# V and Y4 of a Newton-Schulz square root from one product of 256 columns per matrix, where there were two of 128

## The chip, the cores and the metric

The kernel runs on the 8 cores of one Trainium2 chip. Each core does 128 of the 1024 matrices, with no traffic between cores. The metric is the device time in microseconds of the slowest core for one execution.

## The reference, cut to what matters

```python
x = x + _L0_conv_ref(_gn(x))          # x: 32 x 32 x 128 x 128, float32
# _gn: per pair of matrices (2 channels of 32, 16 groups) subtract the mean, divide by sqrt(var + 1e-5)
normA = jnp.sqrt(jnp.sum(A2 * A2, axis=(1, 2)))
Y = A2 / normA[:, None, None]; Z = I
for _ in range(5):                    # NUM_ITER
    T = 0.5 * (3.0 * I - jnp.matmul(Z, Y))
    Y = jnp.matmul(Y, T)
    Z = jnp.matmul(T, Z)
sA = Y * jnp.sqrt(normA)[:, None, None]
```

All five iterations are carried out in float32 on 128 x 128 matrices. The kernel has folded them into ten products per matrix.

## The kernel before, in words

A core's 128 matrices are worked in 8 steps (STEPS) of 16 matrices. A step has 4 batches of 4 matrices (BATCH_MATS); a batch fills one PSUM bank (4 x 128 columns of float32), and the ten products are called by batch: `aa`, `pp1`, `y2`, `w2`, `ww`, `pp2`, `v`, `y4`, `w4`, `y5`. Each is four matmuls of 128 x 128 by 128 columns. The compiler makes two records (one weight load and one matmul each) of every float32 matmul, and one of a transpose.

What a batch goes through: TensorE makes AA (`aa`), VectorE makes P of it (`p_from_banks`), P squared (`pp1`) becomes Z (`z_from_banks`), Z times A gives Y2 (`y2`), which ScalarE copies out of PSUM (`y2_copy`, L740) into `y2_t`; `w2` gives W (`w_copy`, L746). W is needed transposed as well: in step 0 TensorE does it (`wt`), in steps 1 to 7 VectorE transposes the squares of 32 x 32 (`transpose_w`, L1248), the DMA queue of SyncE moves twelve of the squares (`move_w`) and ScalarE the four on the diagonal (`w_square`, L773) into `w_t`. `ww` and `pp2` give Q (`q_from_banks`). Then `v` is Q with W transposed, `y4` is Q with Y2, both with Q as the stationary operand. ScalarE copies V (`v_copy`, L756) and Y4 (`y4_copy`, L762) out. `w4` (V, Q) gives T5 through VectorE (`t5_from_banks`), which is written over Q, and `y5` (Y4, T5) gives the result. `y5_scaled` (L768) scales it into `y2_t`, and GpSimd adds x (`x_plus_y5`, L535) in place in `x_sb`, from where SyncE stores it (`store`). In the last step VectorE does the last two (`out_from_banks`).

`x_sb` has SLOTS = 5 slots of a step each. `load(s, b)` brings x; a load into a used slot waits until the four stores of the step before in it have landed. `load_t(s, b)` brings x transposed into one of two `a_t`. `statistics` (L1085) and the small products `mean` and `sq` give mean and norm; `make_a_n` (L720) and `make_a_t` (L732) scale. These small chains are cut for step 0 into three (FIRST_PARTS: batch 0, batch 1, batches 2 and 3), and then one for each step.

GpSimd also adds multiples of the unit matrix (`a_shift`, `w_shift`, L496, and the diagonal squares, L508).

Every engine runs its calls in one order written out in the code, in order, with waits on semaphores. The order of TensorE and the PSUM bank of each product stand in the table of `turns()`; an entry is (kind, step, batch, bank). A product waits until its bank's earlier content has been copied out (`claim`). All ten kinds of product go through `products`, L1782; the transposes of step 0, 1 and 7 go through L1777, the `mean` product is L1768, `sq` is L1773, and `keep_warm` (L1872) issues transposes of the unit matrix that nobody reads.

## Time and profile before

| what | us |
|---|---|
| device time, median of 2 runs (331.92 to 332.43) | 332.17 |
| the profiled execution's own time | 332.04 |
| its span on its slowest core, core 6 | 329.4 |
| spans of the eight cores | 324.7 to 329.4 |
| TensorE busy in the span | 316.2 (96%) |
| ScalarE busy | 231.4 (70%) |
| VectorE busy | 217.3 (66%) |
| GpSimd busy | 176.6 (54%) |

The span runs from the first to the last instruction of a core; 2.6 us of the profiled execution lie outside it. PE is TensorE's matmul side, PEld its weight loads, DVE is VectorE, ACT ScalarE, POOL GpSimd, SP SyncE with its DMA queue. PEclk is the granted clock of TensorE as a share of its full 2.4 GHz.

### The profile page before, as it was taken

The page shows a single profiled execution, that of the slowest core. Times are in us where ns is not written, and L with a number is a line of the kernel's source. Part 1 is how long each engine was busy: PE and PEld are TensorE (multiplying, and loading weights), DVE is VectorE, ACT ScalarE, POOL GpSimd, SP SyncE. Part 2 cuts the span into 40 slices and gives each one's busy share as a digit, 9 for nine tenths or more (in the row PEclk, how much of TensorE's full clock was granted, in tenths as well). Part 3 has the DMA queues.
Part 4 walks back from the last instruction along what each step waited for, and adds up shares of the span by engine and source line. Part 5 has one row for each costly group of instructions (what it writes and reads, how often), then busy time and mean ns, then how long its engine had stood idle before and what let it go on. Part 6 is the DMA issues. An engine that isn't in the chain of part 4 may idle for free.

```text
span 329.4 us, 9599 instructions; the slowest of 8 cores (324.7 to 329.4 us)
## 1 busy us (share of the span) xinstructions
PE 316.2 (96%) x2729; PEld 311.4 (95%) x2729; DVE 217.3 (66%) x531; ACT 231.4 (70%) x556; POOL 176.6 (54%) x146
## 2 busy tenths in 40 slices
PE   4889999999989999999999999999999999999994
PEld 3789999999989999999999999999999999999994
DVE  2889898894737688755596758754757365535354
ACT  1254999898895799749987899749997547454420
POOL 0031532086459577965693389881888398406500
PEclk9999999999999999999999999999999999999998
DMA  5986111634546732884337443344241342230082
GB/s 126 251 166 225 36 36 37 91 91 99 129 135 157 210 85 49 206 213 98 114 113 225 99 131 110 98 109 113 71 122 42 96 131 58 82 88 2 19 270 97
DMA packets 23089, 38.10 MB, mean 116 GB/s; under 512 B 4736, under 2 KB 4736, under 8 KB 23040
## 3 DMA queue, kind: packets, MB, share of 16 engines
q1 hardware_dynamic: 23040, 37.51, 43.4%
q8 instruction: 24, 0.39, 0.6%
q14 instruction: 25, 0.20, 0.3%
HBM read 15.73 MB, written 8.39 MB: 73 GB/s over the span
## 4 chain that ended last, share of the span: by engine, by line
PE 75%; DMA 8%; SPq 5%; ACT 4%; issue 3%; POOL 2%; DVE 2%; DVEq 0%; POOLq 0%; ACTq 0%
PE bank L1782 72%; DMA x_sb<-x 5%; PE bank L1777 3%; SPq L355 2%; DMA a_t<-x_t 2%; POOL p_n L508 2%; SPq L342 1%; DMA out<-x_sb 1%; ACT a_n L720 1%; ACT a_t L732 1%; SPq L347 1%; POOL x_sb L535 1%; ACT y_t L768 1%; ACT w_n L746 1%; DVE blocks_w L1248 0%
## 5 line engine op out<-in xcount | busy, mean ns | idle before, releaser
L508 POOL TENSOR_TENSOR p_n<-blocks_p,eye_sum 32x512 f32<-32x512 f32 x48 | 60.7, 1265 | 49.5 <-DVE blocks_p L1248 38.4
L1782 PE MATMUL bank<-p_n,p_t 128*128 128x128 f32 x512 | 67.6, 277 | 0.2
L1782 PEld LDWEIGHTS bank<-p_n,p_t 128*128 128x128 f32 x512 | 62.0, 192 | 0.5 <-issue 0.5
L496 POOL TENSOR_TENSOR a_n<-a_n,eye_shift 128x512 f32<-128x512 f32 x32 | 40.6, 1273 | 31.0 <-PE bank L1782 29.2
L496 POOL TENSOR_TENSOR w_n<-w_n,eye_shift 128x512 f32<-128x512 f32 x32 | 40.5, 1276 | 27.3 <-PE bank L1782 25.9
L535 POOL TENSOR_TENSOR x_sb<-x_sb,y_t 128x512 f32<-128x512 f32 x28 | 35.5, 1274 | 26.0 <-ACT y_t L768 24.1
L732 ACT ACTIVATE a_t<-a_t,a_bias,a_scale 128x128 f32<-128x128 f32 x112 | 45.7, 491 | 2.0 <-DMA a_t<-x_t 2.0
L720 ACT ACTIVATE a_n<-x_sb,a_bias,a_scale 128x128 f32<-128x128 f32 x112 | 45.9, 491 | 0.5 <-DVE a_bias L1145 0.2
L768 ACT ACTIVATE y_t<-bank,out_scale 128x128 f32<-128x128 f32 x112 | 31.9, 369 | 14.8 <-PE bank L1782 14.5
L1782 PE MATMUL bank<-q_n,y_t 128*128 128x128 f32 x256 | 34.2, 277 | 2.4 <-ACT y_t L762 1.2
L1782 PE MATMUL bank<-a_t,a_n 128*128 128x128 f32 x256 | 35.1, 282 | 0.8 <-ACT a_t L732 0.8
L1248 DVE STREAM_TRANSPOSE blocks_p<-p_t 128x512 f32<-128x512 f32 x48 | 32.1, 693 | 3.4 <-ACT p_n L773 1.6
L1782 PE MATMUL bank<-a_t,z_n 128*128 128x128 f32 x256 | 34.2, 277 | 0.0
L1782 PEld LDWEIGHTS bank<-q_n,y_t 128*128 128x128 f32 x256 | 31.1, 192 | 3.1 <-issue 3.0
L1782 PE MATMUL bank<-q_n,v_t 128*128 128x128 f32 x256 | 33.9, 276 | 0.0
L1782 PE MATMUL bank<-z_n,y_t 128*128 128x128 f32 x256 | 33.9, 277 | 0.0
L1217 DVE TENSOR_TENSOR p_t<-w_t,bank 128x512 f32<-128x512 f32 x32 | 21.3, 677 | 19.0 <-PE bank L1782 19.0
L1782 PE MATMUL bank<-w_t,q_n 128*128 128x128 f32 x256 | 33.8, 275 | 0.0
L1782 PE MATMUL bank<-y_t,q_n 128*128 128x128 f32 x256 | 33.7, 275 | 0.0
L1085 DVE BATCH_NORM_STATS2 stats<-x_sb 128x6 f32<-128x256 f32 x64 | 25.4, 420 | 12.3 <-DMA x_sb<-x 12.1
L1782 PE MATMUL bank<-w_t,w_n 128*128 128x128 f32 x256 | 33.1, 276 | 0.0
L1782 PEld LDWEIGHTS bank<-a_t,a_n 128*128 128x128 f32 x256 | 31.9, 196 | 1.2 <-issue 1.0
(74 smaller groups left out, 532.2 us busy)
## 6 DMA issues: line engine op xcount, KB each, us to landing
x_sb<-x SPq DMA_DIRECT2D x32, 256.0 KB, 7.2
out<-x_sb SPq DMA_DIRECT2D x32, 256.0 KB, 3.2
p_n<-blocks_p SPq DMA_DIRECT2D x120, 64.0 KB, 2.0
a_t<-x_t SPq DMA_DIRECT2D x28, 256.0 KB, 4.7
w_t<-blocks_w SPq DMA_DIRECT2D x84, 64.0 KB, 2.0
```

What stands on the lines that cost most here:

```text
L355: sp.dma_start(dst[j * SQUARE:(j + 1) * SQUARE, i], blocks[i * SQUARE:(i + 1) * SQUARE, j]).then_inc(moved, MOVES)
L496: return nc.gpsimd.tensor_tensor(tile[:, bs(b)], tile[:, bs(b)], on_batch(eyes), ALU.add)
L508: return nc.gpsimd.tensor_tensor(dst[rows, i], blocks_p[rows, i], eyes[rows, rows].unsqueeze(1).broadcast_to([SQUARE, STEP_MATS, SQUARE]), ...
L535: nc.gpsimd.tensor_tensor(x_sb[:, s % SLOTS, bs(b)], x_sb[:, s % SLOTS, bs(b)], y2_t[s % 2][:, bs(b)], ALU.add).then_inc(out_ready, 1)
L720: ins = nc.scalar.activation(a_n[s % 2][:, m], x_sb[:, s % SLOTS, m], ACT.Identity, scale=a_scale[:, s % 2, m:m + 1], bias=a_bias[:, s % 2 ...
L732: ins = nc.scalar.activation(a_t[s % 2][:, m], src, ACT.Identity, scale=a_scale[:, s % 2, m:m + 1], bias=a_bias[:, s % 2, m:m + 1])
L768: ins = nc.scalar.activation(y2_t[s % 2][:, m], bank_of("y5", s, b)[:, i], ACT.Copy, scale=out_scale[:, s, m:m + 1])
L1085: nc.vector.bn_stats(stats[:, s % 2, g], pair.rearrange("p m j -> p j m")).then_inc(chain_sem(chain_of(s, b), "stats_done"), 1)
L1217: nc.vector.tensor_tensor(split(p2_t[:, bs(b)]), in_squares(w_t[s % 2], b), split(bank_of("ww", s, b)[:]), ALU.add).then_inc(p2t_ready, 1)
L1248: return nc.vector.transpose(in_squares(blocks, b), split(src))
L1777: ins = nc.tensor.transpose(into[:, i], src(m), eye[:])
L1782: ins = nc.tensor.matmul(into[:, i], lhs_t(m), rhs(m), start=True, stop=True)
```

## The change

`v` and `y4` have the same stationary operand, Q. After the change W transposed and Y2 lie side by side in one tile `w_y2` (16 KB for each partition, two of them), and one matmul of 256 columns makes V and Y4 of a matrix. A bank holds two matrices then, so a call `vy(s, h)` does half a batch (h from 0 to 7), two matmuls of 256 columns. `vy_copy(s, h)` copies the bank to `v_y4`, 512 elements for each partition as before: 64 copies, as many as `v_copy` and `y4_copy` were together. Y2 has to get beside W, in the order of its squares: `y2_by_squares`, a new copy on ScalarE, 32 of them. `y2_t` has one buffer now, not two; the scaled result goes to the V half of `v_y4`, from where GpSimd reads it. The place in SBUF comes from `x_sb`, which has 4 slots now. FIRST_PARTS has two chains: batch 0, and batches 1 to 3. All orders, on all engines and the DMA queue, are new.

```diff
-SLOTS = 5
+SLOTS = 4
+HALVES = 2 * BATCHES
+HALF_MATS = BATCH_MATS // 2
...
-        ("pp2", 3, 2, 3), ("v", 3, 0, 7), ("pp2", 3, 3, 1), ("aa", 5, 3, 0), ("v", 3, 1, 6), ("y4", 3, 0, 4), ("v", 3, 2, 7),
+        ("mean", 7, 0, 0), ("aa", 5, 3, 1), ("y5", 3, 0, 6), ("vy", 3, 3, 7), ("vy", 3, 4, 0), ("sq", 7, 0, 3), ("vy", 3, 5, 4),
...
-        y2_t = [sb(f"y2_t_{i}", matrices) for i in range(2)]
+        y2_t = sb("y2_t", matrices)
-        w_t = [sb(f"w_t_{i}", by_squares) for i in range(2)]
+        w_y2 = [sb(f"w_y2_{i}", [N, 2, SQUARES, STEP_MATS, SQUARE]) for i in range(2)]
+        w_t = [pair[:, 0] for pair in w_y2]
+        y2_s = [pair[:, 1] for pair in w_y2]
-        v_t = sb("v_t", matrices)
-        y4_t = sb("y4_t", matrices)
+        v_y4 = sb("v_y4", [N, STEP_MATS, 2, N])
...
-        FIRST_PARTS = [range(0, 1), range(1, 2), range(2, 4)]
+        FIRST_PARTS = [range(0, 1), range(1, 4)]
...
+        def in_pairs(tile):
+            return tile[:].rearrange("p (h c) j -> p h c j", c=2)
...
             def y2_copy(s, b):
                 act.wait_ge(y2_ps, done(s, b))
+                if s >= 1:
+                    act.wait_ge(w2_ps, done(s - 1, b))
+                    act.wait_ge(y2s_ready, done(s - 1, b))
+                nc.scalar.activation(y2_t[:, bs(b)], bank_of("y2", s, b)[:], ACT.Copy).then_inc(y2_ready, 1)
+
+            def y2_by_squares(s, b):
+                act.wait_ge(y2_ready, done(s, b))
                 if s >= 2:
-                    act.wait_ge(out_ready, done(s - 2, b))
-                nc.scalar.activation(y2_t[s % 2][:, bs(b)], bank_of("y2", s, b)[:], ACT.Copy).then_inc(y2_ready, 1)
+                    act.wait_ge(vy_ps, halves_of(s - 2, b))
+                nc.scalar.activation(in_squares(y2_s[s % 2], b), split(y2_t[:, bs(b)]), ACT.Copy).then_inc(y2s_ready, 1)
...
-            def v_copy(s, b):
-                act.wait_ge(v_ps, done(s, b))
+            def vy_copy(s, h):
+                act.wait_ge(vy_ps, half_done(s, h))
                 if s >= 1:
-                    act.wait_ge(w4_ps, done(s - 1, b))
-                nc.scalar.activation(v_t[:, bs(b)], bank_of("v", s, b)[:], ACT.Copy).then_inc(v_ready, 1)
-
-            def y4_copy(s, b):
-                act.wait_ge(y4_ps, done(s, b))
-                if s >= 1:
-                    act.wait_ge(y5_ps, done(s - 1, b))
-                nc.scalar.activation(y4_t[:, bs(b)], bank_of("y4", s, b)[:], ACT.Copy).then_inc(y4_ready, 1)
+                    act.wait_ge(y5_ps, done(s - 1, h // 2))
+                    act.wait_ge(out_ready, done(s - 1, h // 2))
+                nc.scalar.activation(v_y4[:, hs(h)], in_pairs(bank_of("vy", s, h)), ACT.Copy).then_inc(vy_ready, 1)
...
-            def v(s, b):
-                into = claim("v", s, b)
-                pe.wait_ge(q_ready, done(s, b))
-                products(into, b, lambda m: q_n[:, m], lambda m: t_of(w_t[s % 2], m), v_ps)
-
-            def y4(s, b):
-                into = claim("y4", s, b)
-                pe.wait_ge(q_ready, done(s, b))
-                products(into, b, lambda m: q_n[:, m], lambda m: y2_t[s % 2][:, m], y4_ps)
+            def vy(s, h):
+                into = in_pairs(claim("vy", s, h))
+                pe.wait_ge(q_ready, done(s, h // 2))
+                pe.wait_ge(y2s_ready, done(s, h // 2))
+                for i, m in enumerate(halves_mm(h)):
+                    ins = nc.tensor.matmul(into[:, i], q_n[:, m], w_y2[s % 2][:, :, :, m, :], start=True, stop=True)
+                ins.then_inc(vy_ps, 1)
```

Three places of the new orders follow, as rows of the instructions in their order on an engine.

The DMA queue of SyncE at the start of the program. `x_sb<-x` is a load of a batch of x, `a_t<-x_t` one of x transposed. Before:

```order
L342 DMA x_sb<-x 128x512 x8
L347 DMA a_t<-x_t 128x512
L342 DMA x_sb<-x 128x512 x5
L347 DMA a_t<-x_t 128x512 x2
L342 DMA x_sb<-x 128x512
```

And after:

```order
L364 DMA x_sb<-x 128x512 x9
L369 DMA a_t<-x_t 128x512
L364 DMA x_sb<-x 128x512 x2
L369 DMA a_t<-x_t 128x512 x2
L364 DMA x_sb<-x 128x512
```

The first eight loads were those of step 0, (1,0), (1,1), (2,1) and (1,3), and `load(1, 2)` was the eleventh DMA. Now the first nine are step 0, (1,0), (1,1), (1,2), (2,0) and (1,3): `load(1, 2)` is the seventh, `load(1, 3)` the ninth.

TensorE in step 4, where Q comes ready and V and Y4 are made; `p2_n,p2_t` is `pp2`, `w_t_0,q_n` is `v`, `y2_t_0,q_n` is `y4`, `w_y2_0,q_n` is `vy`, `z_n,y2_t` is `w2` of step 5. Before:

```order
L1782 MATMUL bank7<-p2_n,p2_t 128x128 x4
L1782 MATMUL bank0<-w_t_0,q_n 128x128 x4
L1773 MATMUL bank1<-sq_row,sum_w 128x16
L1782 MATMUL bank4<-z_n,y2_t_1 128x128 x4
L1782 MATMUL bank0<-p2_n,p2_t 128x128 x4
L1782 MATMUL bank5<-w_t_0,q_n 128x128 x4
L1782 MATMUL bank4<-p2_n,p2_t 128x128 x4
L1782 MATMUL bank2<-y2_t_0,q_n 128x128 x4
```

And after:

```order
L1776 MATMUL bank1<-p2_n,p2_t 128x128 x4
L1848 MATMUL bank0<-w_y2_0,q_n 128x256 x2
L1776 MATMUL bank2<-z_n,y2_t 128x128 x4
L1848 MATMUL bank4<-w_y2_0,q_n 128x256 x2
L1776 MATMUL bank5<-p2_n,p2_t 128x128 x4
L1848 MATMUL bank3<-w_y2_0,q_n 128x256 x2
L1848 MATMUL bank0<-w_y2_0,q_n 128x256 x2
L1848 MATMUL bank5<-w_y2_0,q_n 128x256 x2
```

A call of four matmuls of 128 columns has become one of two matmuls of 256 columns; V and Y4 of two matrices come out together.

The DMA queue where a slot of `x_sb` is used again; `out<-x_sb` is a store, `p_n<-blocks_p` with a wait for `p2_blocks` the first of the eight moves of `move_p2`. Before, for step 6, the waiting load being `load(6, 0)`:

```order
L351 DMA out<-x_sb 128x512 [waits out_ready] x4
L347 DMA a_t<-x_t 128x512 [waits y2_ps] x3
L342 DMA x_sb<-x 128x512 [waits out_stored_1]
L342 DMA x_sb<-x 128x512
L347 DMA a_t<-x_t 128x512 [waits y2_ps]
L342 DMA x_sb<-x 128x512
```

And after, for step 5, the loads being (5,2), (5,0), (5,1) and, last, (5,3):

```order
L373 DMA out<-x_sb 128x512 [waits out_ready] x2
L364 DMA x_sb<-x 128x512
L364 DMA x_sb<-x 128x512 [waits out_stored_1]
L364 DMA x_sb<-x 128x512
L377 DMA p_n<-blocks_p 32x512 [waits p2_blocks,pp2_ps]
L377 DMA p_n<-blocks_p 32x512 x7
L369 DMA a_t<-x_t 128x512 [waits y2_ps] x2
L364 DMA x_sb<-x 128x512
```

Slot 1 goes from step 1 to step 5 now, not to step 6, and `load(5, 3)` stands behind eight moves of squares and two loads of x transposed. In TensorE's table 19 products of batches or half batches stand between `y5(1, 3)` and the `mean` product of step 5; before, 27 stood between `y5(0, 3)` and the `mean` product of step 5, and 47 between `y5(1, 3)` and that of step 6.

## Rows read from the trace of the kernel before

**Rows 1.** The cores view: span of each core and granted TensorE clock.
```profile
core 2: 324.7 us, clock 0.999
...
core 6: 329.4 us, clock 0.996
```

**Rows 2.** Windows of core 6: busy us (and records) of each engine, clock, DMA.
```profile
20.00:40.00 20.00, 19.10 (x167) 18.85 (x168) 18.86 (x60) 14.64 (x38) 6.32 (x5) 1.00 0.53 140
40.00:80.00 40.00, 39.93 (x358) 39.77 (x357) 32.91 (x86) 36.31 (x93) 17.42 (x14) 1.00 0.33 67
80.00:120.00 40.00, 38.59 (x345) 38.36 (x344) 25.84 (x58) 31.01 (x73) 24.56 (x21) 1.00 0.57 146
120.00:160.00 40.00, 39.22 (x349) 38.89 (x348) 27.07 (x59) 32.22 (x80) 28.35 (x23) 1.00 0.53 133
160.00:200.00 40.00, 39.99 (x358) 39.78 (x357) 29.02 (x64) 35.07 (x87) 24.92 (x21) 1.00 0.48 141
200.00:240.00 40.00, 39.91 (x353) 39.44 (x352) 26.22 (x58) 32.46 (x79) 28.89 (x24) 1.00 0.34 94
240.00:280.00 40.00, 40.00 (x360) 39.97 (x360) 22.81 (x39) 26.74 (x63) 30.45 (x26) 1.00 0.35 92
```

**Rows 3.** Groups by form: TensorE's products and weight loads (busy, mean ns, idle before).
```profile
L1782 PE MATMUL bank<-w_t,q_n 128*128 128x128 f32 x256 | 33.8, 275 | 0.0
L1782 PE MATMUL bank<-y_t,q_n 128*128 128x128 f32 x256 | 33.7, 275 | 0.0
...
L1782 PEld LDWEIGHTS bank<-w_t,q_n 128*128 128x128 f32 x256 | 31.2, 192 | 0.0
...
L1777 PEld LDWEIGHTS bank<-eye,p_t 128*128 128x128 f32 x64 | 7.5, 141 | 0.5 <-issue 0.5
```

**Rows 4.** The chain that ended last: start, us, what, one piece of SyncE's queue.
```profile
41.53 0.44 PE bank L1777 x4
...
75.16 0.59 SPq L355
...
210.47 0.24 PE bank L1768 x2
...
217.39 82.86 PE bank L1782 x736
```

**Rows 5.** Groups by form: ScalarE's copies.
```profile
L756 ACT ACTIVATE v_t<-bank 128x512 f32<-128x512 f32 x32 | 19.0, 594 | 15.4 <-PE bank L1782 15.3
...
L773 ACT ACTIVATE w_t<-blocks_w 32x512 f32<-32x512 f32 x28 | 17.5, 626 | 4.6 <-DVE blocks_w L1248 4.1
```

**Rows 6.** VectorE's timeline at the start: idle before a row in brackets.
```profile
11.08 0.43 DVE L1085 BATCH_NORM_STATS2 stats<-x_sb 128x6 f32<-128x256 f32 x1 [0.31 <-DMA x_sb<-x]
...
14.28 1.11 DVE L1190 TENSOR_SCALAR a_n<-x_sb,mean,a_scale 128x128 f32<-128x128 f32 x4
...
17.93 0.43 DVE L1085 BATCH_NORM_STATS2 stats<-x_sb 128x6 f32<-128x256 f32 x1 [2.22 <-DMA x_sb<-x]
...
19.25 0.69 DVE L1198 SCALAR_TENSOR_TENSOR p_t<-a_t,bank 128x512 f32<-128x512 f32 x1
```

**Rows 7.** The chain that ended last, 123 to 148 us: a slot used again.
```profile
125.88 1.15 ACT y_t L768 x4
...
127.17 1.28 POOL x_sb L535
...
134.77 1.27 POOL x_sb L535
...
136.11 4.13 DMA out<-x_sb
...
140.30 4.93 DMA x_sb<-x
```

**Rows 8.** Timelines of VectorE and TensorE, 145 to 149 us.
```profile
145.33 0.43 DVE L1085 BATCH_NORM_STATS2 stats<-x_sb 128x6 f32<-128x256 f32 x1 [2.93 <-DMA x_sb<-x]
...
148.49 1.13 PE L1782 MATMUL bank<-q_n,y_t 128*128 128x128 f32 x8 [0.78 <-DVE q_n L1230]
```

More of the change, by code:

```diff
@@ L463, in _ @@
-            store(3, 3)
+            for b in range(1, 4):
+                load_t(7, b)
             move_p2(5)
@@ new lines, in _ @@
+            y2_by_squares(1, 3)
+            y2_copy(2, 2)
+            y5_scaled(0, 2)
+            w_copy(2, 1)
+            y2_copy(2, 3)
+            w_copy(2, 2)
+            y5_scaled(0, 3)
+            y2_by_squares(2, 0)
+            for h in range(2):
+                vy_copy(1, h)
+            y2_by_squares(2, 1)
+            w_copy(2, 3)
+            y2_by_squares(2, 2)
+            vy_copy(1, 2)
+            w_square(2, 0)
+            for h in range(3, 5):
+                vy_copy(1, h)
@@ new lines, in _ @@
+            make_a_n(6, 2)
+            make_a_t(6, 3)
+            make_a_n(6, 3)
+            y2_copy(5, 0)
+            for k in range(4):
+                p2_beside(4, k)
+            y2_copy(5, 1)
+            y2_by_squares(4, 3)
+            y2_copy(5, 2)
+            w_copy(5, 0)
+            y2_copy(5, 3)
+            for b in range(1, 4):
+                w_copy(5, b)
+            y2_by_squares(5, 0)
+            vy_copy(4, 0)
+            y2_by_squares(5, 1)
+            for h in range(1, 3):
+                vy_copy(4, h)
```

2090 lines of the change are left out of this document (1014 added, 1076 removed), and 104 rows, old and new, of the table W4_SCALE.

## The prediction, made before the changed kernel ran

> **What bounds the kernel now.** I read the cores first: the slowest, core 6, has a span of 329.4 us and a granted clock of 0.996; core 2 has 324.7 [rows 1]. So the same program loses some 5 us on some cores, and none of it by the clock. Then the windows of core 6 [rows 2]: from 20 to 280 us TensorE is busy in all but 0.90 + 0.07 + 1.41 + 0.78 + 0.01 + 0.09 + 0.00 = 3.3 us. It bounds the kernel, and a change pays only if TensorE does less, starts earlier, or waits less. ScalarE is the next: 36.31 of 40 us (91%) from 40 to 80, and over 20 to 240 us 14.64 + 36.31 + 31.01 + 32.22 + 35.07 + 32.46 = 181.7 of 220 us (83%). Last I read the chain and the timelines for the waits that are left [rows 4, 6, 7, 8].
>
> **What one wide product saves.** From 240 to 280 us TensorE starts 360 records in 40.00 us [rows 2], that is 111.1 ns each, at full clock. V and Y4 have 256 records each [rows 3], 512 in all, 56.9 us. After the change there are 256 records of 256 columns. What does one cost? It hangs on what makes the 111.1 ns. At 2.4 GHz they are 267 clocks, which reads as two clocks for each of 128 columns and about 11 more. If the columns set the pace, a record of 256 columns takes 2 x 106.7 + 4.4 = 217.7 ns, and the pair saves 4.4 ns: 256 x 4.4 = 1.1 us. If the weight load sets it, a wide record is as quick as a narrow one, and 256 x 111.1 = 28.4 us go.
>
> Two rows speak on this. The `mean` products move only 8 columns, and two records of them take 0.24 us [rows 4], 120 ns each: that speaks for the load. The transposes speak against it: their loads last 141 ns where those of the products last 192 ns [rows 3], 51 ns less, and still four transposes of 128 columns take 0.44 us [rows 4], 110 ns each. A load that is 51 ns lighter quickens nothing, so with 128 columns moving it is the columns that last. Loads and columns seem to be nearly equal, each some 107 ns, and I take the 1.1 us. Both ends stay: 28.4 us saved, or none, if the 4.4 ns grow with the columns. That the moving operand now jumps between squares costs nothing: V's did before, at 275 ns for each record, as Y4's plain one [rows 3].
>
> The Trainium skill (TensorE: Matmul & The Clock Gate, Back-to-back issue gap) says otherwise for streams of loads and matmuls: 81 ns for each matmul at 128 columns and 131 at 512, so cost grows far more slowly than columns. By a straight line between them 256 columns cost 1.2 times as much as 128; on 111.1 ns that is an estimate of 134 ns, and 256 x (222 - 134) = 22.6 us saved, which would end near 309 us. No row of before has over 128 columns.
>
> **What the copies cost.** The copies out of PSUM stay 64 of 512 elements; V's were 594 ns each [rows 5]. New are 32 `y2_by_squares`, out of SBUF into squares. The nearest row is `w_square`, from SBUF and as long: 626 ns [rows 5]. 32 x 0.626 = 20.0 us on ScalarE. What hides them is ScalarE's idle time: of the 38.3 us between 20 and 240 us they take 24 x 0.626 = 15.0 us (24 stand ahead of the last `y2_copy` of step 6), and its share rises from 83% to 197 / 220 = 89%. That is just below the 91% at which, from 40 to 80 us, TensorE lost 0.07 us [rows 2]. So it can be carried, but over 200 us and not 40, and a copy late by a little now delays what is queued behind it on ScalarE: `w_copy`, `y2_copy` and `vy_copy`, on which `w2`, `w4` and the bank claims wait. I put 1.5 us of new waits on TensorE here; bounds 0 and 9 us (worked out at the rivals).
>
> New waits of the copies themselves: `vy_copy` waits for GpSimd's addition of the step before. The least distance is between `y5(6, 1)` or `y5(6, 2)` and the half batch that follows it, some 9 us in TensorE's order; a scaling (1.15 us) and an addition (1.28 us) [rows 7] fit in it. `y2_copy` with one buffer waits for products and copies of a step earlier. Both at nothing; if GpSimd were late with squares (it does one in 1.3 us), up to 1 us.
>
> **The start.** VectorE stood 2.22 us at 17.93 for `load(1, 2)`, the eleventh DMA, with the scales of batches 1 to 3 queued behind, and P of batch 0 came at 19.25 [rows 6]. The fifth load was there at 11.08, so each further one took (17.9 - 11.0) / 6 = 1.15 us. As seventh, `load(1, 2)` lands near 13.4, and `load(1, 3)`, ninth, near 15.6. That wait goes. But now `statistics` on `load(1, 3)` stands ahead of `make_a_n(0, 0)`, which ran at 14.28 before [rows 6]: it moves to about 16.1. Then a 1.1 us call, aa of batch 0 after it (1 us and a latency), and P at some 18.3 with two batches of a_n ready, not one. What is late next is the loads of step 2 and 3. One chain less takes about 14 small operations from VectorE, which is the queue that everything there waits for. I take -1.5 us; bounds -3 and +1 (if `load(1, 3)` lands at 17 or later). Core 2, whose loads come earlier, gains less.
>
> **Four slots.** Before, a used slot cost once: from 125.88 through scaling, GpSimd (four squares between its two additions, 6.1 us), the store (4.13) and the load (4.93) to 145.33, where VectorE had waited 2.93 us, and TensorE then 0.78 us for Q [rows 7, 8]. This was slot 1, with 47 products to spare before the `mean`. With four slots there are four refills, with 30, 19, 23 and 24 products in between, and 8 x 111.1 = 0.89 us each. The tight one is step 5: 19 x 0.89 = 16.9 us. Its chain: scaling 1.2 + addition 1.3 + store 4.1 + first load 4.9 = 11.5, no squares between; but `load(5, 3)` is behind eight moves and two loads, ten issues of about 0.6 us (a move's issue took 0.59 [rows 4]), so 11.5 + 6 + 1 for statistics = 18.5. That is 1.6 us late. I take +1.5 us for all four, bounds 0 and 5 (0.78 to 1.6 us at three or four of them).
>
> **Sum.** The profiled execution took 332.0 us, 329.4 of span and 2.6 outside: 332.0 - 1.1 - 1.5 + 1.5 + 1.5 = 332.4. It lies 0.1 us under the median, so 332.5.
>
> **The rivals.**
> - *The weight load sets the pace.* For it: 8 columns cost what 128 do. Against: the transposes. All 28.4 us go if ScalarE keeps up: 332.5 - 28.4 = 304. ScalarE then is at over 95%, so rather 304 to 312.
> - *ScalarE becomes the bound* (slower). Place: steps 1 to 5, where it makes the a_n and a_t of the next steps beside the copies. It can only fill its idle time as far as products come in time; before, its idle is mostly waits for TensorE, 15.3 us for V alone [rows 5]. The point is its share: at 0.91 the 197 us of work fit into 216 of 220 us, at 0.86 they need 229, 9 us too many. Then 332.5 + 9 = 341.5. Against: at 40 to 80 us it held 91%.
> - *The loads are late* at three or all four refills, each costing what the one before did or a little more (0.78 to 1.6 us), with VectorE's order blocked behind `statistics` at each: 332.5 + 4 = 336.5.
> - *The new order only takes waits away*: the start gives 3 us, the 3.3 us of waits between 20 and 280 shrink to 1, the wide product 1.1: 332.0 - 6.4 = 325.6. Core 2's 324.7 shows that such a span is possible.
>
> **How the numbers follow.** Chances: my forecast 0.55; the load sets the pace 0.06; ScalarE 0.15; late loads 0.11; waits vanish 0.13. The likeliest case alone has 329.5 to 335.5. The range leaves out the first rival (0.06), half of the upper tail of ScalarE's (0.06) and a part of the last (0.03): 325.5 to 341. Over 2% (6.6 us, about what a measurement of this kernel can tell from no change) faster means under 325.5: 0.06 and under half of the last rival, together 0.11. Slower means over 338.8: most of ScalarE's, 0.14, and 0.02 of the late loads', together 0.16. The rest is 0.73.
>
> **What would show it.** In the profile after: records of 256 columns start 217 ns after each other (near 111: the first rival; near 134: the skill's rule). ScalarE's new row at 0.6 us x32 and its share near 89% between 20 and 240 us, with TensorE's idle under 3 us in these windows; if a stretch has TensorE waiting for ScalarE's `y2_t`, `w_n` or `v_y4` by several us, it is the second. VectorE's wait for x at 18 us gone and P of batch 0 before 19. A wait of VectorE for x ahead of step 5's `mean`. I am wrong if the time leaves 329 to 336, and wrong in a step if the parts only add up by chance.

## The result and the profile after

The changed kernel took 342.12 us in the median (338.25 to 384.06, 11 runs), the kernel before in the same job 333.06 us (331.85 to 336.95, 10 runs). The ratio is 1.0235, with a 95% interval of 1.019 to 1.0281: slower, while the interval leaves open whether by more or less than 2%. A second job gave 340.11 against 332.35 us, ratio 1.0229 (1.016 to 1.0299). The likeliest forecast was no change, 332.5 us. Ratios leave out the runs in a slower state, where some cores had a lower mean granted clock (without them the median of the first job is 340.65 us), and in e2, e10 and e11 below nearly every run had two or more cores near 0.9 that alone set the time, so that only their other cores can be compared.

The profiled execution of after took 342.36 us. Its cores, which answer to [rows 1]:

```profile
core 1: 340.6 us, clock 0.987
core 2: 329.3 us, clock 0.993
...
core 6: 335.2 us, clock 0.972
```

Before, the spans lay between 324.7 and 329.4 us; now between 329.2 and 340.6. So the quickest core takes 4.5 us more and the slowest 11.2; core 5 alone took the same, 329.1 and 329.2 us. The cores differ more from each other, and the clock, which was 0.996 or more, has fallen a little. The windows of core 1, the slowest (the columns are those of [rows 2]):

```profile
20.00:40.00 20.00, 18.90 (x165) 18.69 (x165) 17.89 (x53) 14.46 (x36) 6.87 (x6) 1.00 0.37 83
40.00:80.00 40.00, 38.79 (x330) 38.06 (x329) 30.86 (x78) 38.03 (x93) 15.18 (x13) 1.00 0.35 91
80.00:120.00 40.00, 40.00 (x318) 38.76 (x318) 22.31 (x38) 31.85 (x74) 28.93 (x24) 1.00 0.40 108
120.00:160.00 40.00, 33.73 (x264) 32.02 (x263) 29.68 (x78) 29.90 (x73) 18.64 (x15) 1.00 0.59 144
160.00:200.00 40.00, 36.59 (x271) 34.96 (x271) 24.42 (x49) 31.81 (x79) 27.07 (x23) 0.91 0.54 139
200.00:240.00 40.00, 39.97 (x323) 38.92 (x322) 27.97 (x67) 34.11 (x79) 28.47 (x23) 1.00 0.44 124
240.00:280.00 40.00, 39.87 (x325) 38.48 (x324) 26.23 (x46) 32.51 (x80) 25.78 (x21) 1.00 0.32 86
```

The loss has a place: TensorE stands still for 6.3 us between 120 and 160 us and 3.4 us between 160 and 200. From 80 to 120 and after 200 it is as dense as before. (A window with more wide records has fewer of them, so the counts can't be compared with those of before.)

To put all eight cores on one scale I added up, from the starts of TensorE's records after 20 us, what each interval is longer than the pace of a dense stretch. Mean over the cores: the work left at 20 us fell from 295.3 to 293.8 us; the waits (intervals over by more than 0.04 us, the steady small excess apart) rose from 6.6 to 12.8 us; the extra time of records run at half clock rose from 0 to 2.6 us; the small excess fell from +0.4 to -0.3. Together -1.5 + 6.2 + 2.6 - 0.7 = +6.6 us, which is the whole rise of the mean span, 326.9 to 333.5. Between 120 and 160 us the waits rose by 4.8 us, between 40 and 80 by 1.0 and between 160 and 200 by 0.9; between 80 and 120 they fell by 1.1, and the rest is small. The repeat of the kernel after has 12.8 and 3.5 us.

**One wait on every core.** Core 2, the one that lost least in that stretch: the product of the means of step 4, VectorE's last scale, ScalarE's a_n and a_t, and the `aa(4, 0)` that wants them.

```profile
125.69 0.29 PE L1762 MATMUL bank<-mean_sum,mean_w 128*128 128x8 f32 x2
...
131.16 0.17 DVE L1184 SCALAR_TENSOR_TENSOR a_bias<-bank,mean 128x16 f32<-128x16 f32 x1
...
131.81 1.65 ACT L736 ACTIVATE a_n<-x_sb,a_bias,a_scale 128x128 f32<-128x128 f32 x4
133.36 1.63 ACT L748 ACTIVATE a_t<-a_t,a_bias,a_scale 128x128 f32<-128x128 f32 x4
...
135.14 1.13 PE L1776 MATMUL bank<-a_t,a_n 128*128 128x128 f32 x8 [2.08 <-ACT a_t L748]
```

From the product of the means to `aa(4, 0)` 9.45 us pass: 5.5 until the last scale starts, 3.8 from its end over a_n and a_t. TensorE has only six products and the one of squares to put in between. (From the start of the record before the gap to the start of the one behind it are 2.36 us; that is how intervals are given below.) In the kernel before, on the same core:

```profile
77.96 0.29 PE L1768 MATMUL bank<-mean_sum,mean_w 128*128 128x8 f32 x2
...
116.82 0.29 PE L1768 MATMUL bank<-mean_sum,mean_w 128*128 128x8 f32 x2
...
123.52 1.06 PE L1782 MATMUL bank<-a_t,a_n 128*128 128x128 f32 x8
```

Here the means at 77.96 us are those of step 4, 45.6 us ahead of `aa(4, 0)`, and those at 116.82 are already step 5's. TensorE's order says the same (numbers of `mean_product` count chains; step s has chain s + 2 before, since the first step has three, and s + 1 after):

```text
before: aa(3, 0) ... mean_product(6) mean_product(7) aa(4, 0)   chain 6 = step 4, 7 = step 5
after:  aa(3, 0) ... mean_product(5) aa(4, 0)                   chain 5 = step 4
```

So the fifth slot had let the statistics run a step ahead, and the chain of small operations lay beside 40 us of products: 50 products stood between the means of step 4 and `aa(4, 0)`, now six. But this is the place of one entry of the new order as well as the missing slot. In the other steps from 1 to 7 the new order still has 16 to 26 products there, step 5 with its used slot 21. And in e2 below x of step 4 had landed on core 0 by 115.1 us, the `mean` product came at 131.05 all the same, and the interval ahead of `aa(4, 0)` was 2.36 us as here. No run moved that `mean` product forward, so it isn't shown that four slots force this wait.

**A wait that differs by core.** Core 1, 125 to 129 us: VectorE stands for x of step 4, with `p_t` queued behind it, and TensorE behind that. In e1, the repeat, TensorE's interval there was 4.3 us on core 1 and nothing on core 2.

```profile
126.64 0.43 DVE L1124 BATCH_NORM_STATS2 stats<-x_sb 128x6 f32<-128x256 f32 x1 [3.58 <-DMA x_sb<-x]
```

```profile
128.72 1.13 PE L1776 MATMUL bank<-p_n,p_t 128*128 128x128 f32 x8 [3.09 <-DVE p_t L1256]
```

**The clock.** Core 6 after its wait ahead of `aa(4, 0)`, in windows of 4 us; the clock column is the last but two:

```profile
138.00:142.00 4.00, 1.44 (x11) 1.11 (x11) 2.45 (x7) 3.97 (x11) 3.53 (x4) 1.00 0.44 115
142.00:146.00 4.00, 3.99 (x21) 4.00 (x22) 1.45 (x3) 4.00 (x11) 2.15 (x2) 0.57 0.47 163
146.00:150.00 4.00, 4.00 (x30) 3.80 (x30) 3.53 (x9) 2.92 (x8) 0.00 (x0) 1.00 0.07 16
```

TensorE was busy 1.44 of 4 us, and in the next 4 us the granted clock was 0.57: 1.2 GHz for 3.4 us of it, full before and after. The 21 records of that window take 4 us where the next one has 30. On seven of the eight cores such a stretch of 3.4 or 6.8 us begins between 135 and 143 us; core 1 has its own behind the waits at 188 to 193 us. In the kernel before no core had one between 20 us and the last few us. The Trainium skill (TensorE: Matmul & The Clock Gate, HAM oscillation — how this bites in real kernels) describes it so: a wait for data that breaks a stream of products can put TensorE back to half clock, and the next products start slow. The trace agrees on seven cores of eight, after waits shorter than those of the page's example: 2.08 us without work on core 2.

**What did as forecast.** The groups by form, and two pieces of core 1's chain:

```profile
L1848 PE MATMUL bank<-w_y,q_n 128*128 128x256 f32 x256 | 66.4, 387 | 2.3 <-DVE q_n L1269 2.1 <-issue 0.2
...
L763 ACT ACTIVATE w_y<-y_t 128x512 f32<-128x512 f32 x32 | 19.8, 629 | 0.2
```

```profile
148.05 0.89 PE bank L1776 x8
148.94 0.87 PE bank L1848 x4
```

Eight narrow records take 0.89 us, 111 ns each; four wide ones 0.87 us, 217 ns each. The 32 `y2_by_squares` take 19.8 us.

**The start**, on core 6 (compare [rows 6]):

```profile
15.53 1.11 DVE L1229 TENSOR_SCALAR a_n<-x_sb,mean,a_scale 128x128 f32<-128x128 f32 x4
...
19.23 0.69 DVE L1237 SCALAR_TENSOR_TENSOR p_t<-a_t,bank 128x512 f32<-128x512 f32 x1 [1.07 <-PE bank L1776]
```

VectorE's wait for x at 18 us is gone, yet P of batch 0 comes at 19.23 us, as before at 19.25: it now waits for TensorE's product. And core 6 is one of the better ones; only core 5 gained, 0.9 us. In the kernel before P came at 16.5 to 17.0 us on cores 0, 2, 4 and 7, and comes now at 18.2 to 19.0; in the mean of the cores it went from 17.7 to 18.7 us.

### The profile page after: what moved, and what is told of

It is laid out like the page before. It is cut to its first block, busy times and chain, and to the rows that moved or that the text cites. A ratio compares the mean times of both kernels' runs of the same rounds, so it can differ in the third digit from the quotient of the medians.

```text
span 340.6 us, 9251 instructions; the slowest of 8 cores (329.2 to 340.6 us)
## 1 busy us (share of the span) xinstructions
PE 317.1 (93%) x2465; PEld 304.7 (89%) x2465; DVE 219.5 (64%) x517; ACT 247.9 (73%) x587; POOL 176.7 (52%) x146
## 4 chain that ended last, share of the span: by engine, by line
PE 68%; DMA 11%; SPq 5%; issue 5%; DVE 4%; POOL 4%; ACT 2%; DVEq 0%; ACTq 0%; POOLq 0%
PE bank L1776 51%; PE bank L1848 14%; DMA x_sb<-x 10%; SPq L377 3%; PE bank L1771 3%; POOL p_n L526 1%; POOL a_n L514 1%; DMA out<-x_sb 1%; SPq L364 1%; POOL x_sb L553 1%; DVE stats L1124 1%; DVE x_sb L1282 1%; DVE blocks_p L1287 0%; PE bank L1767 0%; ACT a_t L748 0%
## 5 line engine op out<-in xcount | busy, mean ns | idle before, releaser
L1848 PE MATMUL bank<-w_y,q_n 128*128 128x256 f32 x256 | 66.4, 387 | 2.3 <-DVE q_n L1269 2.1
L1776 PE MATMUL bank<-q_n,v_y 128*128 128x128 f32 x512 | 67.2, 278 | 0.3 <-DVE q_n L1275 0.3
L1776 PEld LDWEIGHTS bank<-q_n,v_y 128*128 128x128 f32 x512 | 63.8, 194 | 1.6 <-issue 0.6
L780 ACT ACTIVATE v_y<-bank 128x512 f32<-128x512 f32 x64 | 37.3, 595 | 31.3 <-PE bank L1848 31.0
L1848 PEld LDWEIGHTS bank<-w_y,q_n 128*128 128x128 f32 x256 | 45.0, 194 | 6.8 <-issue 2.7
L553 POOL TENSOR_TENSOR x_sb<-x_sb,v_y 128x512 f32<-128x512 f32 x28 | 35.4, 1272 | 20.9 <-ACT v_y L786 18.7
L786 ACT ACTIVATE v_y<-bank,out_scale 128x128 f32<-128x128 f32 x112 | 31.4, 372 | 10.4 <-PE bank L1776 9.6
L1776 PEld LDWEIGHTS bank<-a_t,a_n 128*128 128x128 f32 x256 | 33.2, 200 | 4.3 <-issue 3.9
L1275 DVE SCALAR_TENSOR_TENSOR q_n<-bank,eye 128x512 f32<-128x512 f32 x32 | 21.9, 685 | 18.3 <-PE bank L1776 17.8
L1776 PE MATMUL bank<-w_y,w_n 128*128 128x128 f32 x256 | 33.3, 275 | 0.0
```

Source lines behind the costliest of these rows:

```text
L553: nc.gpsimd.tensor_tensor(x_sb[:, s % SLOTS, bs(b)], x_sb[:, s % SLOTS, bs(b)], v_y4[:, bs(b), 0], ALU.add).then_inc(out_ready, 1)
L780: nc.scalar.activation(v_y4[:, hs(h)], in_pairs(bank_of("vy", s, h)), ACT.Copy).then_inc(vy_ready, 1)
L786: ins = nc.scalar.activation(v_y4[:, m, 0], bank_of("y5", s, b)[:, i], ACT.Copy, scale=out_scale[:, s, m:m + 1])
L1275: nc.vector.scalar_tensor_tensor(q_n[:, bs(b)], bank_of("w4", s, b)[:], -0.5 / W4_SCALE, on_batch(eye_15), ALU.mult, ALU.add).then_inc(t5_ ...
L1776: ins = nc.tensor.matmul(into[:, i], lhs_t(m), rhs(m), start=True, stop=True)
L1848: ins = nc.tensor.matmul(into[:, i], q_n[:, m], w_y2[s % 2][:, :, :, m, :], start=True, stop=True)
```

## The experiments

"The waits" below are TensorE's, counted as above, mean over the eight cores unless a core is named. e1 to e4 ran in one job (kernel before 332.35 us), e5 to e8 in the next (332.49), then e9 to e11 (332.26), and e12 (333.40).

**e1, the kernel after again,** without an edit, as the yardstick of its job.

> The changed kernel as it is, as the yardstick of this group on the same chip. All theories: 1.02 to 1.03 of before. On every core a wait of 2.1 us ahead of aa(4, 0), and half the clock for at least 3.4 us after it; on at least half of the cores a wait of 1 us or more near 43 us.

340.11 us (338.14 to 343.2, 6 runs), ratio 1.0229 (1.016 to 1.0299). Waits 12.8 us, half clock 3.5. The 2.36 us ahead of `aa(4, 0)` were there on all eight cores to within 0.02 us, but half clock followed on seven, not on core 4; the waits near 43 us (up to 3.1) and near 125 us (0 to 4.3) had moved to other cores in part.

**e2, the loads moved forward in SyncE's queue.**

```diff
-            for b in range(1, 3):
-                load_t(2, b)
             load(3, 2)
             load(3, 1)
             load(3, 3)
+            for b in range(1, 3):
+                load_t(2, b)
...
-            move_w(2)
             load(4, 0)
-            store(1, 0)
             load(4, 1)
             load(4, 3)
             load(4, 2)
+            move_w(2)
+            store(1, 0)
```

(and `load(5, 3)` ahead of `move_p2(2)`)

> The changed kernel with three groups of loads moved forward in the DMA queue only: load(3, 1), (3, 2), (3, 3) ahead of two load_t that wait for TensorE, the four loads of step 4 ahead of the twelve moves of move_w(2), load(5, 3) ahead of move_p2(2). Theory X (x comes late because loads stand behind waiting entries and used slots, and VectorE's order is blocked by statistics): the waits near 43 us (0.6 to 2.9 us by core) and near 126 us (0 to 3.1 us) go, those ahead of aa(4, 0) stay, since scales and copies take their 9.4 us after the mean product whose place is fixed; 3 to 5 us faster than the changed kernel, 0.985 to 0.99 of it. Rival A (ScalarE is too full of the new copies): under 1 us. Rival W (the wide product): nothing.

360.94 us (360.33 to 385.19, 8 runs). In the profiled run two cores, at a clock of 0.906 and 0.907, took 357.6 and 359.0 us, the six others 332.0 to 342.2: no gain there either. The wait near 43 us was down to 0.3 us a core. In its place came an interval of 2.9 to 4.2 us at 117 to 120 us on all eight cores; core 0:

```profile
120.41 1.13 PE L1776 MATMUL bank<-w_y,w_n 128*128 128x128 f32 x8 [3.06 <-DMA w_y<-blocks_w]
```

The loads of step 4 wait for `store(0, 2)` to land, and the twelve moves of W now wait behind them, and TensorE for the moves. One queue in order: whatever is put ahead, the next one pays. Near 125 us TensorE had no such wait any more, as theory X had it, and the ones ahead of `aa(4, 0)` stayed at 2.2 to 2.4 us. The four loads of step 4, issued at 108.6 to 111.7 us, had medians to landing of 3.6 to 4.8 us on the eight cores, and VectorE never waited for them.

**e3, two narrow matmuls instead of one wide,** all else as after.

```diff
-                    ins = nc.tensor.matmul(into[:, i], q_n[:, m], w_y2[s % 2][:, :, :, m, :], start=True, stop=True)
+                    nc.tensor.matmul(into[:, i, 0], q_n[:, m], t_of(w_t[s % 2], m), start=True, stop=True)
+                    ins = nc.tensor.matmul(into[:, i, 1], q_n[:, m], t_of(y2_s[s % 2], m), start=True, stop=True)
```

> The changed kernel with each matmul of 256 columns cut into two of 128 from the same tile into the same places, everything else the same. The step of the prediction: 256 records of 217.7 ns become 512 of 111.1 ns, 1.1 us slower than the changed kernel, ratio 1.003. Rival W (the wide product is itself at fault, by its reads or its PSUM writes): faster by several us. All others: 1.000 to 1.005.

340.65 us (339.58 to 364.01, 6 runs), ratio 1.022 (1.0167 to 1.0274). The work left at 20 us rose from 293.6 in e1 to 295.2 us, by 1.6; of it 256 x (2 x 111.1 - 217.7 ns) = 1.15 us are the records themselves. The times, 340.11 and 340.65 us, can't tell 1 us from nothing. So in TensorE's work the wide product is worth what was forecast, about 1 us, far from what the first rival had it save.

**e4, a quarter of each copy into squares,** in steps 2 to 7.

```diff
+                    one = slice(b * BATCH_MATS, b * BATCH_MATS + 1)
+                    nc.scalar.activation(y2_s[s % 2][:, :, one, :].rearrange("p j m c -> p m j c"), split(y2_t[:, one]), ACT.Copy).then_inc(y2s_ready, 1)
```

> The changed kernel with y2_by_squares in steps 2 to 7 copying one matrix of the four of a batch, so Y4 there is made from old values in three of four matrices; all waits and orders stay. A copy of 128 columns takes some 0.3 us where that of 512 took 0.62, so ScalarE has 24 x 0.32 = 7.7 us less to do. Rival A (ScalarE's new load makes the waits): 3 us or more faster than the changed kernel, ratio 0.99 or less, the wait ahead of aa(4, 0) under 1 us. Theory X: under 1 us, the waits near 43 and 139 us the same.

339.09 us (336.82 to 346.28, 6 runs; it leaves three of four matrices of Y4 with old values), ratio 1.0153 (1.0089 to 1.0216). That is 1.0 us under e1 by the medians and some 2.5 by the ratios, with intervals that overlap. Waits 12.2 us instead of 12.8, half clock 2.0 instead of 3.5. The waits near 43 and 125 us stayed, and the one ahead of `aa(4, 0)` was 2.36 us as before. So the part of ScalarE's new work that was left out costs 1 to 2.5 us, between the under 1 of theory X and the 3 of rival A, and the wait ahead of `aa(4, 0)`, which rival A had under 1 us, didn't move: ScalarE isn't the bound.

**e5, TensorE kept busy through the wait.**

```diff
                 into = claim("aa", s, b)
+                if (s, b) == (4, 0):
+                    for _ in range(18):
+                        nc.tensor.transpose(into[:, 0], eye[:], eye[:])
```

> Changed: 18 transposes of the identity into the bank of aa(4,0), after its claim and ahead of its wait for a_t, so that TensorE works (about 18 x 0.12 = 2.2 us) through the 2.1 to 2.4 us in which it stood still on every core of both runs of the kernel after. The products behind are the same. Theory C: the half clock of 3.4 us (6.8 on some cores) that followed at 136 to 142 us is a second cost of that wait; then the stretch goes on most cores, the extra time from half clock falls by 1 to 2 us a core (2.5 in the profile after), and the time by about 1.5 to 2 us, to 338 to 339 for a median of 340 to 342; the time ahead of aa(4,0) itself stays at 2.1 to 2.5 us. Rival D: the clock falls for what all cores draw together, whatever TensorE did just before; then the half clock stays at 136 to 142 us and the time too, within 1 us.

339.42 us (337.07 to 341.5, 6 runs), ratio 1.0186 (1.0137 to 1.0236). Core 7:

```profile
134.98 2.13 PE L1788 MATMUL bank<-eye 128*128 128x128 f32 x18
137.24 1.13 PE L1776 MATMUL bank<-a_t,a_n 128*128 128x128 f32 x8
```

```profile
136.00:140.00 4.00, 3.77 (x33) 3.40 (x31) 2.60 (x7) 4.00 (x11) 3.12 (x3) 1.00 0.54 135
```

In the kernel after the same window of this core has 22 records at a clock of 0.73. On no core of e5 did a stretch of half clock begin between 130 us and the last few us. What was left came behind other waits: near 43 us on two cores, near 125 us on two. The time lost to half clock fell from 2.6 (3.5 in e1) to 0.9 us a core. So at this place the clock falls for TensorE's own idling, as theory C had it. The time fell less than forecast, 0.7 us against e1 with intervals that overlap; in the profiled run the wait near 125 us was an interval of 5.1 us on core 1, the slowest. So the verdict rests on the clock of the eight cores, and a gain in time isn't shown.

**e6, `aa(4, 0)` two products later.**

```diff
-("aa", 4, 0, 2), ("pp2", 2, 0, 6), ("pp2", 2, 1, 1), ("pp2", 2, 2, 2),
+("pp2", 2, 0, 6), ("pp2", 2, 1, 1), ("aa", 4, 0, 2), ("pp2", 2, 2, 2),
```

(with TensorE's calls in that order, and VectorE's `q_from_banks(2, 0)` and `(2, 1)` ahead of `p_from_banks(4, 0)` and `statistics(5, ...)`)

> Changed: aa(4,0) stands two products (pp2(2,0) and pp2(2,1), 1.86 us) later in TensorE's order, and VectorE makes Q of these two batches ahead of the statistics of step 5 instead of behind them. Theory P (placement: the new order puts aa(4,0) only 7 products behind mean(5), while a_t takes 9.4 us): the wait ahead of aa(4,0) shrinks from 2.36 us to 0.3 to 0.9 us on every core, no half clock follows at 136 to 142 us, and the time falls by 2 to 4 us, to 336.5 to 339. Rival S (ScalarE's queue is late by itself, and the product ordered behind it waits wherever it stands): the wait stays over 1.5 us or comes back within 15 us elsewhere, and the time stays within 1 us of the kernel after.

344.71 us (341.93 to 345.8, 6 runs), ratio 1.0343 (1.0296 to 1.0389): slower than after, which neither theory had. Core 2:

```profile
134.94 1.26 POOL L526 TENSOR_TENSOR p_n<-blocks_p,eye_sum 32x512 f32<-32x512 f32 x1 [0.27 <-POOL w_n L514]
...
136.55 3.45 PE L1774 MATMUL bank<-p_n,p_t 128*128 128x128 f32 x16 [3.30 <-DMA p_n<-blocks_p]
```

`pp2(2, 0)` wants P2 of step 2, and that was later still than a_t, which ScalarE had ready at 135.2 us: GpSimd's fourth square ended at 136.2 us, and TensorE's product came at 136.55. Theory P had looked at one supplier of two. The wait came back elsewhere, as rival S said, but for P2 and not for ScalarE. A wait hides what would have waited behind it.

**e7, only the loads of step 3 forward,** the first part of e2's diff.

> Changed: only the four loads of x of step 3 stand ahead of load_t(2,1) and load_t(2,2) in the DMA queue, which wait for TensorE; nothing at step 4 or 5 is moved, as it was in e2. Theory P: the wait near 43 us (0.5 to 2.9 us by core) goes to 0.5 us or less and the half clock at 46 us with it, no new wait near 117 us comes (that one was move_w(2), put behind the loads of step 4 in e2); the time falls by 0.5 to 2 us. Rival: loads that start earlier delay the load_t behind them, and the wait comes back at the products a_t x a_n of step 2; time within 0.5 us or up.

340.9 us (339.32 to 386.74, 7 runs), ratio 1.0235 (1.0195 to 1.0274): nothing gained. The wait near 43 us went, and none came near 117. But on cores 1, 3 and 5 one of 1.1 to 2.0 us came at 35 to 37 us. Core 1:

```profile
36.01 0.43 DVE L1124 BATCH_NORM_STATS2 stats<-x_sb 128x6 f32<-128x256 f32 x1 [2.28 <-DMA x_sb<-x]
36.36 0.67 DVE L1250 SCALAR_TENSOR_TENSOR z_n<-a_n,bank 128x512 f32<-128x512 f32 x1
```

```profile
37.28 1.13 PE L1776 MATMUL bank<-w_y,w_n 128*128 128x128 f32 x8 [1.75 <-DVE z_n L1250]
```

**e8, no stores of steps 0 to 3.**

```diff
             def load(s, b):
-                if s >= SLOTS and b == 0:
-                    sp.wait_ge(out_stored[s % SLOTS], 16 * BATCHES * (s // SLOTS))
+                if s >= SLOTS:
+                    sp.wait_ge(out_ready, done(s - SLOTS, b))
...
             def store(s, b):
+                if s < SLOTS:
+                    return
```

> Changed: out of steps 0 to 3 is not stored (16 of 32 stores left out, so that output is missing), and the loads of x of steps 4 to 7 wait for the computed result of their slot instead of its store. This is the refill chain of four slots without its store: some 3 us of DMA and four queue entries shorter per step. Theory R (late refills of the four slots cost 2 to 4 us: VectorE waits of 3.6 us for x of step 4 near 123 to 127 us and at 190 us, TensorE waits of up to 3.1 us behind them): TensorE's waits near 128 and 190 us go on all cores, VectorE's waits for x fall from 15.2 us to under 8, and the time falls by 2 to 4 us; the waits near 43 and ahead of aa(4,0) stay. Rival A (ScalarE is what makes them late): waits for x fall, TensorE's do not, time within 1 us.

335.31 us (334.04 to 387.15, 12 runs), ratio 1.0082 (1.0056 to 1.0109). This is the large one: 4.8 us under e1, of the 7.8 us by which e1 was over its kernel before. Near 125 us no core had an interval over 0.7 us; the waits fell from 12.8 to 10.1 us and the half clock from 3.5 to 1.4. The 2.36 us ahead of `aa(4, 0)` stayed on all eight cores. What is left, 2.8 us, is about what other terms add up to in the mean of the cores: beyond pace 2.25 for `aa(4, 0)` and 0.67 for the product ahead of it, 1.4 for the clock, less 1.5 of work. How much of the 4.8 us is the refill, and how much the stores' own traffic and places in the queue, this run alone can't say. It also takes away more than the four slots had added: after 20 us VectorE waits for x 3.9 us a core in the kernel before, 5.3 after and 1.4 in e8. The kernel before was not run without its stores, so 4.8 us is an upper figure for the late refills.

**e9, all three suppliers of e6 moved:** e6, and `move_p2(2)` ahead of the loads of step 5, and `p2_square(2, 3)` ahead of `w_shift(2, 1)`.

> Changed: as e6 (aa(4,0) two products later, Q ahead of the statistics), and besides the two things that e6 then waited for are moved ahead: move_p2(2) in front of the loads of step 5 in the DMA queue, and GpSimd's fourth p2_square(2,3) in front of its two w_shift. e6 showed TensorE 3.3 to 4.6 us at pp2(2,0) for P2 of step 2, whose last piece in GpSimd ended at 136.2 us and whose last move left the queue at 134.9 us on core 2, while a_t of aa(4,0) came at 135.0. Theory F (three deliveries are due together, each with 2 us and more behind TensorE, which is ready at 133.05 us): with both moved, P2 comes at about 127.3 + 5.7 + 2.0 = 135.0 us, so the wait at pp2(2,0) falls from 3.5 to about 2.0 us, the one ahead of aa(4,0) is hidden, and the time is 3 to 5 us under e6 and within 2 us of the kernel after: no place in the order there is without a wait of about 2 us. Rival P (only the placement and what e6 overlooked): the wait falls under 1 us, and the time 3 us or more under the kernel after, 335 to 337.

341.61 us (340.34 to 344.85, 4 runs), ratio 1.0294 (1.0248 to 1.0339): 3.1 under e6, within 2 of the kernel after (by the ratios 1.6 us under e6, with intervals that overlap). Core 3:

```profile
134.95 3.65 PE L1773 MATMUL bank<-p_n,p_t 128*128 128x128 f32 x16 [1.99 <-DMA p_n<-blocks_p]
138.39 1.10 PE L1773 MATMUL bank<-a_t,a_n 128*128 128x128 f32 x8
140.86 1.13 PE L1773 MATMUL bank<-p_n,p_t 128*128 128x128 f32 x8 [1.37 <-DVE p_t L1236]
```

The wait for P2 is 2.0 us, as theory F had worked out (intervals of 1.1 to 2.3 us by core); `aa(4, 0)` waits no more, and the next wait is for P of step 4, made too late for the product behind, with intervals of 1.6 to 3.0 us. So this other place doesn't pay either. That no place would, as theory F has it, is argued: two were tried, with the `mean` product where it was.

**e10, the 16 stores of steps 0 to 3 issued by GpSimd.**

```diff
                                         ALU.add).then_inc(out_ready, 1)
+                if s < SLOTS:
+                    pool.wait_ge(out_ready, done(s, b))
+                    nc.gpsimd.dma_start(out[s, :, bs(b)], x_sb[:, s % SLOTS, bs(b)]).then_inc(first_stored[s % SLOTS], 16)
```

> Changed: nothing is left out; the 16 stores of steps 0 to 3 are issued by GpSimd right behind its x_plus_y5 instead of standing in the one DMA queue of SyncE, and each load of steps 4 to 7 waits for the four stores of its slot. e8 (no stores, 335.3 us) made the refills early and SyncE's queue short at once; this keeps the store in the refill's chain and takes only its 16 entries and their waits out of SyncE's queue. Theory Q (it is the one in-order queue, in which the refills stand behind stores, moves and their waits, that makes x late): TensorE's wait at 122 to 125 us (0 to 5 us by core in the kernel after) goes to under 1 us, and the time is 336 to 338. Rival C (it is the chain of the four slots, result, store, then load): x of step 4 is as late as before, the waits at 122 to 125 us stay at 1 to 4 us, and the time is within 1.5 us of the kernel after, or above, as GpSimd pays for the issues.

367.1 us (349.85 to 373.18, 8 runs); in the profiled run cores 6 and 7 took 364.0 and 365.1 at a clock of 0.88, the others 341.5 to 347.6. The wait near 125 us went on all cores, as theory Q had it, but the time went up, as rival C had it for GpSimd's issues. Core 2, in time with GpSimd:

```profile
168.62 0.56 POOL L560 DMA_DIRECT2D out<-x_sb  x1 [0.56 <-POOL x_sb L556]
```

```profile
181.77 1.13 PE L1782 MATMUL bank<-p_n,p_t 128*128 128x128 f32 x8 [3.08 <-POOL p_n L529]
```

Each store costs GpSimd 0.56 us of waiting for its own sum and 0.56 us of issue. Three of them stand ahead of the squares that TensorE waits for: 3 x 1.12 = 3.4 us, and TensorE's interval there was 3.35 to 3.38 us on every core. The Trainium skill (DMA: Bandwidth & Descriptors, Issuing engines are not separate DMA queues) says that DMAs from another engine's queue share the same engines and save only the issuing time. The trace shows the issuing time, 0.56 us on GpSimd; what the sharing costs no run here separates. On an engine that others wait for, the issues cost that time as well.

**e11, e10 and e5 together.**

> Changed: e10 and e5 together: stores of steps 0 to 3 issued by GpSimd, and 18 transposes that keep TensorE busy through the wait ahead of aa(4,0). If the two causes are separate, the gains add: no wait over 1 us at 122 to 125 us, no half clock at 136 to 142 us, 1 us or more under e10, about 335 to 337 us; TensorE's remaining waits then are the start, 0.8 us ahead of aa(4,0) and at most 2 us near 43 us. If e10 gains nothing, this is at e5's 339.4.

366.42 us (364.58 to 368.46, 6 runs), far from the 335 to 337 forecast; in the profiled run four cores took 338.8 to 342.1 us and four 360.5 to 365.4 at a clock near 0.9. No stretch of half clock began between 133 and 144 us on six cores; the interval of 3.4 us near 180 was there on all eight, with a half clock of its own behind it on six. As e10 gained nothing, this says nothing on whether the two causes add.

**e12, only the four stores of step 0 by GpSimd.**

> Changed: only the four stores of step 0 are issued by GpSimd behind its x_plus_y5, the other 28 stay in SyncE's queue. e10 moved 16: TensorE's waits at 122 to 125 us went on all cores, but GpSimd took 1.8 us instead of 1.27 for each x_plus_y5 with its store, and TensorE waited 3.4 us for GpSimd's p_n at 180 us and 2.6 us at 222 on all cores. Here GpSimd pays 4 times, before 120 us, where its row of busy tenths has room. Theory Q (SyncE's queue, with stores ahead of the moves and loads, makes x of step 4 late): the waits at 122 to 125 us are under 1 us on all cores, the 3.4 us at 180 do not come, and the time is 336 to 338.5, 2 to 4 us under the kernel after. Rival G (any DMA issue on GpSimd delays its chain enough): a wait of 1 us or more comes up between 85 and 180 us at GpSimd's p_n, and the time is at or over the kernel after's 340 to 342.

343.61 us (339.61 to 345.59, 6 runs), ratio 1.0217 (1.0154 to 1.0279): no gain, and theory Q, as it was put for these four stores, falls. Rival G had the time but not the reason: the wait for GpSimd at 180 us did not come (two cores had 3.9 and 2.2 us there, ScalarE waiting for the DMA of a_t). But near 125 us the intervals stayed at 0.8 to 4.5 us. Core 1:

```profile
127.42 0.43 DVE L1132 BATCH_NORM_STATS2 stats<-x_sb 128x6 f32<-128x256 f32 x1 [4.67 <-DMA x_sb<-x]
```

The loads had been issued no earlier: from 115.5 us here, 116.3 in after, since ahead of them stand the twelve moves of W, which start when VectorE has made their blocks, at about 108 to 109 us, in either. What differs between the kernels is how long the loads take. For the four loads of step 4, the DMA view gives the median from issue to landing, and VectorE's row its wait:

```text
                   core:  0     1     2     3     4     5     6     7
e1   load to landing us   7.5  10.5   6.0   8.7   8.5   6.4   6.7   5.8
     VectorE's wait       2.4   4.5   0.4   3.8   2.7   1.2   1.1   0
e12  load to landing us   9.8   9.9   6.8   6.4   8.4   6.3   8.5   8.9
     VectorE's wait       4.5   4.7   1.8   1.1   3.2   1.0   3.2   3.6
e8   load to landing us   4.4   5.8   4.1   5.8   6.1   4.2   4.3   5.9
     VectorE's wait       0     0.5   0     0     0.9   0     0     0.7
```

The wait mostly follows the landing time, core by core. And the loads that land late crawl. GB/s of core 1 between 112 and 132 us in slices of half a microsecond, first the kernel after, then e8:

```profile
GB/s 86 131 123 111 78 86 127 127 119 74 82 156 188 221 299 160 41 49 29 53 29 49 41 49 66 148 266 340 377 393 365 197 201 258 373 356 168 135 152 172
```

```profile
GB/s 127 123 115 78 82 127 127 119 17 0 33 66 86 123 111 229 324 361 369 389 385 393 242 61 8 0 0 111 147 250 303 332 332 98 0 33 0 66 94 131
```

In after, 29 to 66 GB/s from 120 to 124.5 us while the DMA engines read as three to nine tenths busy; on core 0, its neighbour, the row falls to between 20 and 98 GB/s in the same slices. Without stores core 1 goes straight to 324 and more. In the kernels with the crawl (after, e1, e12) a `store(1, 0)` stands between the first load of step 4 and the other three. In all but one core of them the first load landed within 4.0 us, the three behind the store took 4.7 to 11.6. In e2, e8 and e10, which don't have it there, the loads of core 1 landed in 4.4, 5.8 and 4.9 us. That speaks for the store, or for its place in the queue; it wasn't tried by itself, as each of these runs changed more.

## Why the prediction went wrong where it did

- **The wide product** was right: 217.7 ns forecast, 217 measured, and e3 gives its 1.1 us back. The first rival fell with it, and so did the estimate of 134 ns from the Trainium skill's figures (TensorE: Matmul & The Clock Gate, Back-to-back issue gap): for these records TensorE's time goes by the columns. The row that spoke for the load [rows 4], 8 columns in 120 ns, was not typical: in the kernel before six of the ten pairs of `mean` records on every core start 30 to 32 ns apart.
- **The copies**: 20.0 us forecast, 19.8 measured. ScalarE's share from 20 to 240 us was forecast at 89% and is 180.2 of 220 us, 82%, on core 1, with more idle time of TensorE in it, and 86% on core 2. From 40 to 80 us core 2 carried more than forecast:

```profile
40.00:80.00 40.00, 40.00 (x338) 39.34 (x337) 30.91 (x76) 39.17 (x100) 16.60 (x14) 1.00 0.32 79
```

  ScalarE at 98%, and TensorE without a gap. The term of 1.5 us lies within what e4 shows for the part of the copies that it left out (1 to 2.5 us). ScalarE as the bound fell.
- **The start** was too good by 1.1 us. The wait for x went, but P of batch 0 stayed at 19.2 us on core 6, not 18.3, and came 1.0 us later in the mean of the cores. Of the 1.5 us less work at 20 us 1.15 are the wide product's; the start gave some 0.4.
- **Four slots** is the step that failed, in size and in kind. In size: the sum put `+1.5` with bounds of 0 and 5, and e8 shows 4.8 us that go with the stores, an upper figure for the late refills. The chain took the first load at 4.93 us, from one row [rows 7]; the loads of step 4 landed after 5.4 to 10.5 us (medians by core, after and e1). And the tight refill was sought by counting TensorE's products, which gave step 5. It was step 4's, with 30 products in between, because its loads stand behind the 7.3 us of the twelve moves of W in SyncE's queue, whose start hangs on VectorE; e2, with the loads ahead of the moves, had no wait for them. In the queue's order that could have been read.
- In kind: the forecast treated a slot as a place for x, and asked when x lands. It was also the lead of the statistics. The **chain from the means to a_t**, 9.4 us, had 45.6 us of cover and now has six products. That cost an interval of 2.36 us and, one product ahead, one of some 0.8 on each core, and no term of the sum and no rival had it. e6 and e9 show that `aa(4, 0)` two products later doesn't give it back, as P2 is due at the same moment. Whether an earlier `mean` product would is open, so how much of this the slot has taken and how much the order isn't shown.
- **The clock**: the forecast took it as it was, 0.996 and up. 2.6 to 3.5 us a core were lost at 1.2 GHz behind the new waits; e5 shows for one of them that TensorE's idling is the cause. So a wait of over 2 us mostly cost itself and some 1.6 us more for each 3.4 us of half clock (the extra time of the cores of e8 that had one such stretch).
- **The sum for the slowest core**: the mean of the cores rose by 6.6 us, the slowest by 11.2 in the profiled run. Waits that hang on a transfer differ by core, and the metric takes the worst one. The sum was made for one core.
- The range, 325.5 to 341.0, holds the second measurement (340.11) and that of the first by the runs that its ratio compares (340.65); the median of all runs of the first lies 1.1 us over it. That it held is luck: its upper end stood so high for the ScalarE rival, which fell. The price of the `late loads` rival (336.5) was of the right sign and too small: its mechanism was right in part, its size and its place were off, and it lacked the lead and the clock. I had written that I would be wrong outside 329 to 336: so it is.

What stays open: why the loads crawl at times (e12), what the `mean` product of step 4 further ahead would give, and whether a kernel with the wide product and five slots would be faster than before by its 1 us, since the tiles don't fit beside five slots. No version here beats the kernel before; the lowest that computes everything is e5, at 339.42, within the interval of the kernel after.

## What to carry to other kernels

When a buffer is taken away, ask what it let run ahead, and not only when it is refilled: list for each consumer the chain that now starts later, its length from the trace and the work that is left beside it. In four runs here, a wait removed in a schedule of several engines in order was worth only the distance to the next supplier; look up all the operands of what comes next before moving anything (e2, e6, e7 and e10 each moved a wait). And price a transfer by the spread of its rows at busy times, on all cores, as the time is the slowest core's.
